# Spreading the score maxima over the tiles of a decoder layer, and splitting its last FFN unit in two halves

**Profile.** One profiled execution on the slowest core, in us unless ns is written; L12 is line 12 of the kernel. 1 busy time (PEld: TensorE's weight loads), 2 busy tenths in 40 slices (PEclk: granted clock), 3 DMA queues, 4 the chain that ended last, 5 costly groups with the idle time before them and its releaser, 6 DMA issues.

```text
span 152.5 us, 2216 instructions; the slowest of 8 cores (150.6 to 152.5 us)
## 1 busy us (share of the span) xinstructions
PE 136.8 (90%) x735; PEld 105.3 (69%) x735; DVE 106.3 (70%) x222; ACT 91.3 (60%) x164; POOL 68.7 (45%) x74
## 2 busy tenths in 40 slices
PE   6998988998979979988989999998999979999960
PEld 2875556744758858866868688896887858868850
DVE  0267371888498782899878987497467696798552
ACT  3465624555696768794968858858569423443420
POOL 8915253278499846645548494244530001301001
PEclk9999996899999999999999999999999999999997
DMA  5799941033852513104340001200000000000000
GB/s 130 149 232 193 214 150 33 0 103 78 226 159 56 154 50 103 50 0 107 120 135 0 0 0 58 97 0 0 0 0 0 0 4 2 2 0 2 17 0 15
DMA packets 4675, 10.07 MB, mean 66 GB/s; under 512 B 660, under 2 KB 2884, under 8 KB 4664
## 3 DMA queue, kind: packets, MB, share of 16 engines
q1 hardware_dynamic: 4520, 9.78, 25.3%
q10 hardware_dynamic: 144, 0.15, 0.5%
HBM read 9.81 MB, written 0.11 MB: 65 GB/s over the span
## 4 chain that ended last, share of the span: by engine, by line
PE 61%; DVE 26%; POOL 4%; issue 4%; ACT 2%; POOLq 0%; DVEq 0%
DVE mx L946 7%; PE ps_a L622 6%; DVE p_lo L954 6%; PE ps_u L658 5%; PE ps_u L659 5%; PE ps_u L660 5%; PE ps_b L643 4%; PE ps_b L644 4%; PE ps_b L645 4%; DVE r_ln L971 3%; PE ps_a L718 3%; PE ps_a L676 2%; PE ps_a L678 2%; PE ps_b L708 2%; PE ps_a L677 2%
## 5 line engine op out<-in xcount | busy, mean ns | idle before, releaser
L946 DVE TENSOR_REDUCE mx<-ps_a 112x1 f32<-112x500 f32 x48 | 31.2, 671 | 10.6 <-PE ps_a L622 10.3
L954 DVE TENSOR_TENSOR p_lo<-p_whole,p_hi 125x896 fp32r<-125x896 f32 x24 | 31.4, 1314 | 5.5 <-ACT p_whole L833 5.5
L831 ACT ACTIVATE p_hi<-ps_b 125x896 fp32r<-125x896 f32 x24 | 22.1, 920 | 17.5 <-PE ps_b L645 17.5
L833 ACT ACTIVATE p_whole<-ps_b 125x896 f32<-125x896 f32 x24 | 21.9, 913 | 0.0
L622 PE MATMUL ps_a<-ct_hi,xq_hi 96*112 96x500 f32 x48 | 19.8, 437 | 2.3 <-DVE mx L946 2.2
L1117 POOL TENSOR_TENSOR v_lo<-v_raw,v_hi 125x384 fp32r<-125x384 f32 x12 | 13.2, 1100 | 13.8 <-ACT v_hi L734 13.8
L658 PE MATMUL ps_u<-p_hi,v_hi 125*97 125x448 f32 x48 | 18.2, 380 | 0.7 <-DVE p_lo L954 0.7
L1111 POOL TENSOR_TENSOR ct_lo<-ct_raw,ct_hi 96x500 fp32r<-96x500 f32 x12 | 16.7, 1395 | 4.8 <-ACT ct_hi L734 4.8
L643 PE MATMUL ps_b<-xq_hi,ct_hi 97*125 97x448 f32 x48 | 18.0, 375 | 0.3 <-ACT p_whole L833 0.3
L644 PE MATMUL ps_b<-xq_lo,ct_hi 96*125 96x448 f32 x48 | 17.6, 368 | 0.0
L1091 POOL TENSOR_TENSOR rstd<-mv,eps 112x1 f32<-112x1 f32 x6 | 2.8, 462 | 33.0 <-DVE mv L922 33.0
(11 more groups left out here) (224 smaller groups left out, 291.4 us busy)
## 6 DMA issues: line engine op xcount, KB each, us to landing
w_raw<-in_w_all SPq DMA_DIRECT2D x9, 384.0 KB, 3.2
ct_raw<-in_ctx_t SPq DMA_DIRECT2D x12, 187.5 KB, 6.9
v_raw<-in_ctx_n SPq DMA_DIRECT2D x4, 562.5 KB
p_whole<-in_x_wqk SPq DMA_DIRECT2D x1, 448.0 KB, 7.8
p_whole<-in_x_wvo SPq DMA_DIRECT2D x1, 448.0 KB, 10.1
cst<-in_consts SPq DMA_DIRECT2D x1, 180.0 KB, 3.7
sw<-in_s_w ACTq DMA_DIRECT2D x1, 145.5 KB, 3.1
xt<-in_x_t SPq DMA_DIRECT2D x1, 112.0 KB, 3.3
```

What stands on the lines that cost most here:

```text
L831: act_f(p_hi[use % 3][0:KT, :, :], src, ACT.Exp, scale=X_SCALE)
L833: act_f(p_raw[use % 2][0:KT, :, :], src, ACT.Exp, scale=X_SCALE).then_inc(exp_raw, 1)
L946: reduce(mx[:, r, chunk:chunk + 1], ps_a[k % 2][0:PT, 0:CHUNK], AX.X, ALU.max).then_inc(a_max, 1)
L954: tt(p_lo[use % 3][0:KT, :, :], p_raw[use % 2][0:KT, :, :], bits(p_hi[use % 3][0:KT, :, :]), ALU.subtract).then_inc(plo_set, 1)
```

**Starting point.**

| what | value |
|---|---|
| median of 3 runs | 154.23 us (154.22 to 154.37) |
| the profiled execution | 154.3 us, span of its slowest core 152.5 us |
| PE busy | 136.8 us (90%) |
| DVE busy | 106.3 us (70%) |
| ACT busy | 91.3 us (60%) |
| POOL busy | 68.7 us (45%) |
| PE busy, 39 to 58 us | 16.90 of 19.00 |
| PE busy, 58 to 77 us | 17.24 of 19.00 |
| PE busy, 77 to 96 us | 18.61 of 19.00 |
| PE busy, 96 to 115 us | 18.30 of 19.00 |

**Computes.**

```python
x = layernorm(x + self_attention(x))                  # 16 heads, 4 groups, causal
# cross attention, 8 heads of 64
q, k, v = x @ Wq, context @ Wk, context @ Wv
attn = softmax(q @ k.T * 64 ** -0.5)                  # 56 x 1500 a head
x = layernorm(x + (attn @ v) @ Wo + bo)
# FFN: 8 experts, top 2 by a softmax gate, and a shared one
scores = softmax(x @ gate_w); w = top2(scores) / sum
y = shared(x) + sum(w[:, e:e+1] * ((silu(x @ w_gate[e]) * (x @ w_up[e])) @ w_down[e]) for e in range(8))
x = layernorm(x + y)
```

**Patch.**

`paces` goes: from the second tile on, one `max` stands behind every tile until all are placed, so image 0 gets 11, image 1 12 and image 2 10. An image's 12 `max` thus end behind tile 9 of the image before, and the next image's begin behind its tile 10. For that, image 2 takes its row blocks in the order in which image 0 does, and the second half of pair 1's queries (`S8`, 1, 1) moves from (1, 0) to (0, 11). `x1` of pair 1 moves from (0, 4) to behind `lo` in (0, 3); the weight pieces move by a tile at most in most places, the first from (0, 0) to (0, 2). In the last FFN unit the product, transposes and splits work in halves; the second half's transpose goes to another bank (`side_ps`), and `down` waits for each half. In `hid` the wait for SiLU comes behind the other two.

```diff
@@ -48,6 +48,7 @@
 DOWN_BLOCKS = W_PIECE // C
 EXPERTS = (EX,) + tuple(range(EX))
 UNITS = len(EXPERTS)
+LAST = PAIRS * UNITS - 1
 HW = 2 * PT
 HX = XR // 2
 SILU_RING, HID_RING, H_RING = 4, 4, 5
@@ -99,17 +100,16 @@
 
 
 
-    ahead = 3
-    paces = {0: (0, 0, 1, 1, 1, 1, 1, 1, 1, 2), 1: (0, 1, 2, 1, 2, 1, 2, 1, 2), 2: (1, 1, 2, 1, 2, 1, 2, 1, 1)}
+    maxes = [(n, k) for n in range(1, B) for k in range(MAXES)][3:]
     lane = {(n, 10): [("mrow", n + 1)] for n in range(B - 1)}
-    lane |= {(0, 0): [("S5", 1)], (0, 2): [("S6", 1), ("stats1", 1)], (0, 4): [("x1", 1)], (0, 5): [("S7", 1)],
-             (0, 7): [("S8", 1, 0)], (0, 9): [("xq_lo", 1, 0)],
-             (1, 0): [("S8", 1, 1)], (1, 3): [("xq_lo", 1, 1)]}
-
-    after = {(3, 0): [("Y", 0, 0)], (3, 1): [("Y", 0, 1)], (3, 2): [("Y", 0, 2), ("stats2", 0)], (3, 4): [("x2", 0)],
+    lane |= {(0, 0): [("S5", 1)], (0, 2): [("S6", 1), ("stats1", 1)], (0, 5): [("S7", 1)],
+             (0, 7): [("S8", 1, 0)], (0, 8): [("xq_lo", 1, 0)],
+             (0, 11): [("S8", 1, 1)], (1, 2): [("xq_lo", 1, 1)]}
+
+    after = {(0, 3): [("x1", 1)], (3, 0): [("Y", 0, 0)], (3, 1): [("Y", 0, 1)], (3, 2): [("Y", 0, 2), ("stats2", 0)], (3, 4): [("x2", 0)],
              (3, 5): [("X2T", 0)], (3, 7): [("logits", 0)], (3, 9): [("gate", 0, 0)], (3, 10): [("gate", 0, 1)],
              (3, 11): [("gate", 0, 2)]}
-    weights = {(0, 0): 2, (0, 5): 3, (0, 9): 4, (1, 3): 5, (1, 8): 6, (2, 3): 7, (2, 7): 8}
+    weights = {(0, 2): 2, (0, 5): 3, (0, 9): 4, (1, 4): 5, (1, 8): 6, (2, 4): 7, (2, 8): 8}
     for n in range(B):
         for t in range(STEPS):
             add(("scores", n, t))
@@ -125,9 +125,9 @@
             elif n and t == 1:
                 add(("lo", n - 1, USES - 1))
             add(*after.get((n, t), ()))
-            if n + 1 < B:
-                first, count = sum(paces[n][:t]) + (0 if n else ahead), sum(paces[n][t:t + 1])
-                add(*(("max", n + 1, k) for k in range(first, first + count)))
+            if t or n:
+                add(*(("max", *m) for m in maxes[:1]))
+                del maxes[:1]
 
             if t == 5:
                 add(("sums", n, 0))
@@ -367,7 +367,7 @@
 
         def max_of(n, k):
 
-            if n:
+            if n % 2:
                 return k % ROWS, k // ROWS
             return k // 6 * 2 + k % 2, k % 6 // 2
 
@@ -378,6 +378,16 @@
 
         def ring(buffer, j, slots, width):
             return buffer[:, j % slots * width:(j % slots + 1) * width]
+
+        def parts(j, width):
+
+            if j == LAST:
+                return [slice(0, width // 2), slice(width // 2, width)]
+            return [slice(0, width)]
+
+        def turned_half(j, half):
+
+            return (side_ps if j == LAST and half else turn_banks[j % 2])[:, half * PT:(half + 1) * PT]
 
         def down_weights(j):
 
@@ -616,7 +626,7 @@
             def maxima(item, n, k):
 
                 (r, chunk), s = max_of(n, k), n % 2
-                pe.wait_ge(xq_hi_set, 1 if n == 0 and k < 6 else 2 * (n // 2 + 1))
+                pe.wait_ge(xq_hi_set, 2 * (n // 2) + (1 if n % 2 == 0 and k < 6 else 2))
                 pe.wait_ge(cthi_set, CHUNKS * n + chunk + 1)
                 wait(pe, a_max, MAXES * n + k - 1)
                 mm(ps_a[k % 2][0:PT, 0:CHUNK], xq_hi[0:CX, n, r * PT:(r + 1) * PT],
@@ -685,9 +695,12 @@
                 pe.wait_ge(hid_set, j + 1)
                 hid = ring(hid_s, j, HID_RING, ED)
                 for half in range(2):
-                    ins = nc.tensor.transpose(turn_banks[j % 2][:, half * PT:(half + 1) * PT],
+                    if j == LAST and half:
+                        pe.wait_ge(hid_set, j + 2)
+                    ins = nc.tensor.transpose(turned_half(j, half),
                                               hid[0:PT, half * 128:(half + 1) * 128], ident[0:PT, 0:PT])
-                ins.then_inc(turned, 1)
+                    if j == LAST or half:
+                        ins.then_inc(turned, 1)
 
             def down(item, j):
                 p, r = j // UNITS, j % UNITS
@@ -698,6 +711,8 @@
                     pe.wait_ge(r_set, 3)
                 pe.wait_ge(h_lo_set, j + 1)
                 for half, w in enumerate(down_weights(j)):
+                    if j == LAST and half:
+                        pe.wait_ge(h_lo_set, j + 2)
                     rows = slice(half * PT, (half + 1) * PT)
                     first, last = r == 0 and half == 0, r == UNITS - 1 and half == 1
                     if r == UNITS - 1:
@@ -846,9 +861,11 @@
                 act_f(ring(silu_s, j, SILU_RING, ED)[0:PT, :], gu_banks[j % 2][:, 0:ED], ACT.Silu).then_inc(silu_set, 1)
 
             def split_hid(item, j):
-                act.wait_ge(turned, j + 1)
                 wait(act, down_done, j - H_RING + 1)
-                copy(ring(h_hi, j, H_RING, HW), turn_banks[j % 2]).then_inc(h_hi_set, 1)
+                for half, cols in enumerate(parts(j, HW)):
+                    act.wait_ge(turned, j + 1 + half)
+                    copy(ring(h_hi, j, H_RING, HW)[:, cols], turned_half(j, half) if j == LAST else turn_banks[j % 2])\
+                        .then_inc(h_hi_set, 1)
 
             stages = {"S0q": S0q, "S0k": S0k, "S3": S3, "S4": S4, "S5": S5, "S7": S7, "S8": S8, "mrow": mrow, "X2T": X2T,
                       "qk_out": qk_out, "vo_out": vo_out, "masks": masks, "ct": split_ct, "v": split_v,
@@ -1028,19 +1045,22 @@
                 p, e = j // UNITS, EXPERTS[j % UNITS]
                 dst, up = ring(hid_s, j, HID_RING, ED)[0:PT, :], gu_banks[j % 2][:, ED:2 * ED]
                 silu = ring(silu_s, j, SILU_RING, ED)[0:PT, :]
+                wait(dve, turned, j - HID_RING + 1)
+                if e != EX:
+                    dve.wait_ge(gate_set, p + 1)
                 dve.wait_ge(silu_set, j + 1)
-                wait(dve, turned, j - HID_RING + 1)
-                if e == EX:
-                    ins = tt(dst, up, silu, ALU.mult)
-                else:
-                    dve.wait_ge(gate_set, p + 1)
-                    ins = stt(dst, up, wt[p][:, e:e + 1], silu, ALU.mult, ALU.mult)
-                ins.then_inc(hid_set, 1)
+                for cols in parts(j, ED):
+                    if e == EX:
+                        ins = tt(dst[:, cols], up[:, cols], silu[:, cols], ALU.mult)
+                    else:
+                        ins = stt(dst[:, cols], up[:, cols], wt[p][:, e:e + 1], silu[:, cols], ALU.mult, ALU.mult)
+                    ins.then_inc(hid_set, 1)
 
             def split_hid(item, j):
-                dve.wait_ge(h_hi_set, j + 1)
-                tt(ring(h_lo, j, H_RING, HW), turn_banks[j % 2], bits(ring(h_hi, j, H_RING, HW)), ALU.subtract)\
-                    .then_inc(h_lo_set, 1)
+                for half, cols in enumerate(parts(j, HW)):
+                    dve.wait_ge(h_hi_set, j + 1 + half)
+                    tt(ring(h_lo, j, H_RING, HW)[:, cols], turned_half(j, half) if j == LAST else turn_banks[j % 2],
+                       bits(ring(h_hi, j, H_RING, HW)[:, cols]), ALU.subtract).then_inc(h_lo_set, 1)
 
             def last(item, p):
 
```

**Outcome.** Over 23 runs of each, side by side, the changed kernel takes 153.2 us (before in the same sessions 154.37 us). The ratio is 0.99, with a 95% interval of 0.9874 to 0.9926: about 1.5 us faster (0.01 of 154.37 us; 1.1 to 1.9 us by the interval). Forecast were 2.6 us; the 153.2 us lie at the upper end of the forecast range (150.5 to 153.2). Disturbed runs are left out of every ratio here.

What follows compares the result with a forecast made beforehand. TensorE was taken as the limit from 39 to 115 us, busy about nine tenths, so only idle time could be regained: 154.23 - 2.1 (loop) - 0.5 (tail) = 151.6 us, between 150.5 and 153.2.

Steps and rivals of the forecast that it cites:

- The loop, forecast at 2.1 us: TensorE's loop, 39 to 115 us: of 3.4 us of waits touched by the new order, 2.1 us counted as gained.
- The waits for reductions and for the reduced maximum: TensorE in the loop: 1.6 us for reductions of maxima should nearly go, 1.1 us for the reduced maximum in part.
- a reduction has two tiles' time: Loop: with one maximum per tile and two banks, a reduction gets over 4 us of TensorE work.
- the wait for the normalized rows (0.7 us): TensorE in the loop: 0.7 us should go, as the weight piece no longer precedes the statistics on GpSimd.
- The tail, forecast at 0.5 us: Last unit's product to last add, 2.86 us: halves save some 0.6 us, VectorE's adds keep about 0.1 us; 0.5 us counted.
- The two adds of VectorE come to nearly end last: Tail: the two VectorE adds behind the split nearly end last and keep about 0.1 us.
- The step that cost most of the difference: Whole kernel: the gains counted from waits, 2.1 and 0.5 us, were subtracted in full from the time of 154.23 us.
- The feared side: Loop: denser image 0 and moved queries make ScalarE late, TensorE waits 3 us for exponentials, 154.7 us; slower by over 0.2%: 0.06.

**Why the prediction was right in its direction and too large.**

**The main cause.** The forecast was 2.6 us of gain, 1.5 us were measured. The gain comes from the even spacing of the maxima: with one maximum behind every tile, and the row order of image 2 that this needs, and nothing else changed, the kernel took 152.94 us, ratio 0.9918 (0.988 to 0.9956), and the loop fell from 77.4 or 77.5 us to between 75.9 and 76.1 us on all eight cores. TensorE's waits for reductions in the loop fell there from 1.4 us (core 0 before) to 0.2 us (core 1), the wait for the reduced maximum from 1.1 to 0.8 us. With the whole change they are 0.3 and 0.6 us on core 0. The spacing also brings two more maxima into image 0; no run separates the evenness from that.

**The loop, forecast at 2.1 us.** On core 0 it is 2.3 us (77.4 to 75.1 us). That this is near the sum is luck, as it is made otherwise. The waits for reductions and for the reduced maximum gave 1.6 us, in the way that was forecast: with one maximum per tile and two banks, a reduction has two tiles' time. The forecast put that at over 4 us; it is 3.2 us (48 tiles in 77.4 us), still far more than the 0.67 us of a reduction. Two waits that were not counted gave 1.0 us, for low parts (0.7) and exponentials (0.3). The step that the wait for the normalized rows (0.7 us) would go, since the weight piece no longer stands ahead of the statistics on GpSimd, failed: it grew to 1.1 us. The piece did move behind, but another thing holds GpSimd up. On core 0, before and after:

```profile
41.47 1.08 DVE L954 TENSOR_TENSOR p_lo<-p_whole,p_hi 125x896 fp32r<-125x896 f32 x1
41.53 1.07 POOL L1091 TENSOR_TENSOR rstd<-mv,eps 112x1 f32<-112x1 f32 x1
```
```profile
41.46 1.53 POOL L1111 TENSOR_TENSOR rstd<-mv,eps 112x1 f32<-112x1 f32 x1 [3.78 <-DVE mv L939]
...
41.86 1.08 DVE L971 TENSOR_TENSOR p_lo<-p_whole,p_hi 125x896 fp32r<-125x896 f32 x1
```

(start us, us, engine, line, operation.) After, an add of one column lasts 1.53 us and ends at 42.99, 0.05 us behind a subtraction of VectorE; the same operation took 0.19 us in the prologue (core 5, at 21.80 us). Before, it was the same: the add ends at 42.60, 0.05 us behind the subtraction. From the end of the statistics (40.98 before, 41.38 us after) to the end of the add 1.62 and 1.61 us pass, so moving the weight piece away gained nothing; the statistics themselves come 0.4 us later, and by that the wait grew. It also goes the other way: the subtractions take 1.09 us in the median and up to 2.69 us. The Trainium skill, "SBUF — State Buffer", section "Who interferes with whom", has the rule: a VectorE instruction with two SBUF inputs contends with a GpSimd instruction that reads SBUF, and the order of issue decides which of the two is blocked. The trace agrees that they hold each other up, with ends 0.05 us apart. On the order it agrees before, where the subtraction started 0.06 us ahead of the add; after, the add started 0.40 us ahead by its record and was held up all the same.

Moving work of pair 1 by a tile only moved the stall. With the transpose of the rows and the first half of the queries one tile later the kernel took 153.2 us, and TensorE waited 1.6 us for a reduction of maxima. With the rows a tile later too it took 153.43 us, and the wait for the reduced maximum was 1.2 us, at the end of 11 us of VectorE work on the chain: VectorE holds image 0 there. Both kernels keep the late load told of below, so their slowest cores say little here; the shortest loop of a core was 75.0 us with the first and 75.6 us with the second. That its subtractions are the part to relieve is argued from their lengths; no run took the contention away.

**The tail, forecast at 0.5 us.** The end itself came out nearly as forecast: product to last add 2.48 us after 2.86 us, so 0.4 us. The two adds of VectorE come to nearly end last, as forecast: TensorE, which carries out the `down` of the unit before only behind the second half's transpose, ends 0.1 us behind them. What failed is a term that the prediction put at nothing without a word: in every unit the wait for SiLU now stands behind the other two waits before the product. By the traces this took the gain back. With the halves and the new order alone the kernel took 154.35 us, ratio 1.0018 (0.9994 to 1.0043). The product began 0.12 us behind SiLU where it had been 0.02 to 0.03 us, and the FFN stretch, from the first gate and up matmul to the last, grew from 27.6 to 28.0 us. With the old order put back the gap was 0.02 us and the stretch 27.6 us; the time, 154.09 us with a ratio of 0.9991 (0.9957 to 1.0024), is too uncertain to show these 0.4 us. In 12 units of core 0 the gap is 0.09 to 0.14 us with the new order and 0.03 to 0.09 us with the old one. Of 12 times 0.09 us, 1.1 us in all, 0.4 us shows; that TensorE's slack in each unit hides the rest is argued and not measured.

**The step that cost most of the difference** is taking the gain of one core for that of the slowest of eight. The fastest core gained 2.2 us, the slowest 1.3 us. Before, all eight cores took the same time for the loop; after, two things keep some of them back.

The first is the load of the values. Before, no core waited for it in the loop; after, ScalarE does on 7 of 8 cores, by 0.2 to 2.9 us, because GpSimd's last read of that buffer ends later (70.10 against 68.68 us on core 0) and the load is issued right behind it. Only the two long waits (2.9 and 2.7 us, cores 3 and 5) reach TensorE: from the 28th to the 31st scores 5.54 and 5.41 us pass there, and 4.38 to 4.48 us on the other six. With one weight piece back in its old place, behind tile 3 of image 1, it is 4.39 to 4.49 us on all eight. The kernel then took 152.51 us, ratio 0.9905 (0.9872 to 0.9938); the distance between fastest and slowest core fell from 2.7 to 1.7 us and the slowest core from 151.3 to 150.7 us, though the fastest lost 0.4 us. That ratio is no better than the change's 0.99, so a gain in time is not shown.

The second is the granted clock: on cores 4 and 6 of the changed kernel TensorE, behind the 1.1 us wait of image 0, ran at the lower of its two levels (1.2 GHz; 0.5 in a slice of the page) for about 3.4 us: matmuls of 448 columns started 0.37 us apart and not 0.20 us. These two start their 13th scores 21.2 us behind their first, the other six 20.0 us behind, so it cost each 1.2 us. With the one weight piece back, one core of eight shows the same (21.2 us). How often this happens and what it adds to the slowest core was not isolated. The slowest core of the profile (core 5) had the late load on top of a start that is as late as that of the slowest core before (39.1 us).

**The feared side,** exponentials that come late because image 0 is denser, at 3 us in all, did not come: the wait for exponentials disappeared, and 0.3 us for sums that ScalarE saves is what is new on the slowest core.

**What to carry to other kernels.**

Where one engine's result feeds another every tile, try even spacing in place of bunches: here two reductions behind one tile cost TensorE 1.4 us of waits in the loop, and one behind each tile 0.2 to 0.3 us. When a step is retimed, follow the buffers that its engine frees and the loads behind them, and price the change on the slowest core and not on a typical one. And a new order of waits in front of an instruction is a change of its own: read the gap between producer and consumer before and after it.

**What the runs showed that was not expected.**

- Three waits in another order, with the late one last, lengthened the step from ScalarE to VectorE from 0.02 to 0.03 us to 0.12 us; a row of VectorE's sequencer (0.05 us) appears between them.
- A GpSimd add of one column took 1.53 us beside a VectorE subtraction that reads two SBUF tensors, and 0.19 us without it; in the kernel before it took 1.07 us there already.
- The granted clock fell on only some cores behind a wait that all cores had: 2 of 8 in this profile showed it, with the same 1.1 us wait on TensorE, and it cost each of the two 1.2 us.
